# The same operations of a three-stage transformer kernel in other written orders on all engines, with other users of the PSUM banks and a begin of its own

### Which function is being tuned?

```python
x = x + 0.5 * _L0_ffn_ref(_layernorm(x), ...)     # two layers
x = x + _L0_attn_ref(_layernorm(x), ...)
x = x + 0.5 * _L0_ffn_ref(_layernorm(x), ...)     # two layers

def _layer(x, wqkv, qs, ksc, wo, lg, lb, w1, b1, w2, b2):
    h = shift_token(x)
    q, k, v = jnp.split(h @ wqkv, 3, axis=-1)     # then 8 heads of 64
    q = l2norm(q) * qs
    k = l2norm(k) * ksc
    q, k = rotary_xpos(q, k)
    o = local_attention(q, k, v)                  # window 64, one window back
    x = x + o @ wo
    h = shift_token(x)
    h = (h - mu) / jnp.sqrt(var + 1e-05) * lg + lb
    a, g = jnp.split(h @ w1 + b1, 2, axis=-1)
    x = x + (a * jax.nn.gelu(g, approximate=False)) @ w2 + b2
    return x
```

### What was edited?

The lists of operations of TensorE, VectorE, ScalarE and GpSimd are written in other orders, in the round and at the edges; each operation itself is the same. The bank table has other users in each bank, and the round is cut at another place in time (its turns are written t - 6 to t - 2 on TensorE, where they were t - 4 to t + 1), so `local` begins at round 7 instead of 6. `first_steps`, `into_attention`, `out_of_attention` and `last_steps` are other lists too. Shown are the bank table, the round of TensorE whole, and the first lines of `first_steps` of three engines (TensorE, VectorE, GpSimd); the rest of the diff is of the same kind.

```diff
--- before.py
+++ after.py
...
-ROUNDS = {0: (6, 32), 1: (38, 62)}
+ROUNDS = {0: (7, 32), 1: (39, 63)}
 ROTA = [
-    [("K1", 1), ("G0", 3), ("V1", 1), ("Q0", 0), ("O0", 2), ("S3", 1)],
-    [("P2", 3), ("P3", 3), ("O1", 3), ("NR", 1), ("W2", 3), ("P1", 2), ("Q1", 0), ("S2", 1), ("V1", 0)],
-    [("TK1", 2), ("WO", 2), ("LT", -1), ("S0", 1), ("VA", 2), ("K0", -1)],
-    [("S1", 2), ("G2", 3), ("TQ0", 1), ("K1", 0), ("NR", 0), ("P0", 1), ("TK0", 0)],
-    [("Q1", 1), ("LT", 0), ("V0", 1), ("TK1", 1), ("CE", 2)],
-    [("S0", 2), ("S2", 2), ("K0", 0), ("TQ1", 1), ("V0", 0), ("YT", 3), ("TQ0", 0)],
-    [("P1", 3), ("O0", 3), ("G1", 3), ("P0", 2), ("P2", 2), ("P3", 2), ("O1", 2), ("RS", 2)],
-    [("TQ1", 2), ("S3", 2), ("TK0", 1), ("S1", 1), ("Q0", -1)],
+    [("CE", 4), ("Q1", 3), ("S2", 4), ("P0", 4), ("TQ1", 3)],
+    [("S2", 5), ("YT", 5), ("TQ0", 4), ("S0", 4), ("O0", 5), ("S3", 4), ("TQ0", 3), ("Q1", 2)],
+    [("S3", 5), ("TK1", 4), ("P2", 5), ("G1", 4), ("LT", 1), ("S0", 3)],
+    [("O0", 6), ("K0", 3), ("S1", 4), ("NR", 3), ("K0", 2), ("TK1", 3)],
+    [("V0", 4), ("VA", 4), ("V1", 4), ("P1", 5), ("TQ1", 4), ("V0", 3), ("V1", 3), ("P1", 4), ("P2", 4)],
+    [("P3", 6), ("O1", 6), ("K1", 3), ("P3", 5), ("O1", 5), ("LT", 2), ("G2", 4), ("Q0", 2)],
+    [("P0", 5), ("TK0", 4), ("WO", 3), ("TK0", 3), ("S1", 3)],
+    [("NR", 4), ("RS", 4), ("Q0", 3), ("G0", 4), ("W2", 4), ("K1", 2)],
 ]
 BANK = {(name, lag % 2 if name not in OF_PAIRS else 0): b for b, users in enumerate(ROTA) for name, lag in users}
 FIRST_USERS = {
     0: [
...
@@ -807,421 +816,471 @@
             turn_ln(1)
             project(0, 0, K)
             project(0, 0, Q)
+            project(0, 0, V)
             project(0, 1, K)
-            project(0, 0, V)
             project(0, 1, Q)
             project(1, 0, K)
             project(1, 1, K)
+            project(0, 1, V)
             project(1, 0, Q)
+            turn(0, 0, K)
             project(1, 1, Q)
-            project(0, 1, V)
-            turn(0, 0, K)
             turn(0, 0, Q)
+            turn(0, 1, Q)
+            scores(0, 0)
+            project(1, 0, V)
             turn(0, 1, K)
-            scores(0, 0)
-            turn(0, 1, Q)
+            turn_ln(2)
+            project(1, 1, V)
             scores(0, 1)
-            turn_ln(2)
-            project(1, 0, V)
             turn_ln(3)
-            project(1, 1, V)
             project(2, 0, K)
+            project(2, 1, K)
...
         def local(phase):
             for s in range(*ROUNDS[phase]):
                 t = 2 * s
-                project(t - 1, 1, Q)
-                turn_p(t - 3, 1)
-                project(t - 1, 1, K)
-                turn(t - 2, 1, K)
-                turn_p(t - 3, 2)
-                scores(t - 2, 0)
-                values(t - 3, 0)
-                turn_p(t - 3, 3)
-                wo(t - 4)
-                turn(t - 2, 1, Q)
-                values(t - 3, 1)
-                to_gate(s - 3, 0)
-                scores(t - 2, 1)
-                to_gate(s - 3, 1)
-                wo(t - 3)
-                turn_ln(t)
-                to_gate(s - 3, 2)
-                to_up(s - 3, 0)
-                project(t - 1, 0, V)
-                to_up(s - 3, 1)
-                to_up(s - 3, 2)
-                project(t - 1, 1, V)
-                turn_ln(t + 1)
-                down(s - 3)
-                project(t, 0, K)
-                project(t, 0, Q)
-                turn(t - 1, 0, Q)
-                turn(t - 1, 0, K)
-                turn_p(t - 2, 0)
-                turn(t - 1, 1, K)
-                turn_p(t - 2, 1)
-                project(t, 1, K)
-                scores(t - 1, 0)
-                turn(t - 1, 1, Q)
-                turn_p(t - 2, 2)
-                project(t, 1, Q)
-                values(t - 2, 0)
-                turn_p(t - 2, 3)
-                center(s - 2)
-                project(t, 0, V)
-                values(t - 2, 1)
-                scores(t - 1, 1)
-                var(s - 2)
-                turn_y(s - 3)
-                project(t + 1, 0, K)
-                turn_p(t - 1, 0)
-                turn_rstd(s - 2)
-                project(t + 1, 0, Q)
-                project(t, 1, V)
-                turn(t, 0, K)
-                turn(t, 0, Q)
+                values(t - 6, 0)
+                turn_p(t - 6, 3)
+                project(t - 4, 0, V)
+                center(s - 4)
+                values(t - 6, 1)
+                scores(t - 5, 1)
+                var(s - 4)
+                project(t - 3, 0, K)
+                project(t - 4, 1, V)
+                turn_p(t - 5, 0)
+                turn_rstd(s - 4)
+                turn_y(s - 5)
+                project(t - 3, 1, K)
+                turn_p(t - 5, 1)
+                project(t - 3, 0, Q)
+                turn(t - 4, 0, K)
+                turn(t - 4, 0, Q)
+                project(t - 3, 1, Q)
+                turn(t - 4, 1, K)
+                scores(t - 4, 0)
+                wo(t - 6)
+                turn_p(t - 5, 2)
+                turn_p(t - 5, 3)
+                turn(t - 4, 1, Q)
+                values(t - 5, 0)
+                values(t - 5, 1)
+                to_gate(s - 4, 0)
+                to_gate(s - 4, 1)
+                project(t - 3, 0, V)
+                scores(t - 4, 1)
+                turn_ln(t - 2)
+                wo(t - 5)
+                project(t - 3, 1, V)
+                to_gate(s - 4, 2)
+                to_up(s - 4, 0)
+                to_up(s - 4, 1)
+                to_up(s - 4, 2)
+                project(t - 2, 0, K)
+                down(s - 4)
+                project(t - 2, 0, Q)
+                turn_p(t - 4, 0)
+                turn(t - 3, 0, K)
+                turn_p(t - 4, 1)
+                project(t - 2, 1, K)
+                turn(t - 3, 0, Q)
+                turn_ln(t - 1)
+                turn(t - 3, 1, Q)
+                turn(t - 3, 1, K)
+                turn_p(t - 4, 2)
+                project(t - 2, 1, Q)
...
@@ -2056,671 +2116,755 @@
 
         def first_steps():
             ln_stats(0)
-            ln_stats(1)
-            ln_stats(2)
             ln_scale(0)
             ln_rows(0)
+            ln_stats(1)
             y0_up(0)
-            ln_stats(3)
             ln_scale(1)
-            ln_stats(4)
             ln_rows(1)
-            ln_stats(5)
             y0_up(1)
             sum_squares(0, 0, K)
             sum_squares(0, 0, Q)
             sum_squares(0, 1, K)
-            rotate_cos(0, 0, Q)
-            rotate_sin(0, 0, Q)
             rotate_sin(0, 0, K)
+            rotate_sin(0, 1, K)
             rotate_cos(0, 0, K)
             rotate_cos(0, 1, K)
             sum_squares(0, 1, Q)
-            rotate_sin(0, 1, K)
+            root(0, 0)
+            rotate_sin(0, 0, Q)
+            root(0, 1)
+            rotate_cos(0, 0, Q)
+            root(0, 2)
             rotate_sin(0, 1, Q)
-            root(0, 0)
+            root(0, 3)
             rotate_cos(0, 1, Q)
-            root(0, 1)
-            root(0, 2)
...
@@ -4755,20 +4959,19 @@
             ln_root(1)
             rest_of_y(0, 0)
             rest_of_y(0, 1)
+            rest_of_y(1, 0)
+            rest_of_y(1, 1)
+            rotate_add(0, 0, K)
+            rotate_add(0, 1, K)
             rotate_add(0, 0, Q)
-            rotate_add(0, 0, K)
-            rest_of_y(1, 0)
-            ln_root(2)
-            ln_root(3)
-            ln_root(4)
-            rest_of_y(1, 1)
-            rotate_add(0, 1, K)
             rotate_add(0, 1, Q)
             normalise_qk(0, 0, K)
             normalise_qk(0, 0, Q)
+            normalise_qk(0, 1, Q)
             normalise_qk(0, 1, K)
             rotate_add(1, 0, K)
...
```

More of the change, by code:

```diff
@@ new lines, in local @@
+                down(s - 4)
[10 more added lines that the diff above has]
+                project(t - 2, 1, Q)
+                scores(t - 3, 0)
+        def into_attention():
+            values(TURN - 6, 0)
+            turn_p(TURN - 6, 3)
+            project(TURN - 4, 0, V)
+            center(PAIRS - 4)
+            values(TURN - 6, 1)
+            scores(TURN - 5, 1)
+            var(PAIRS - 4)
+            project(TURN - 3, 0, K)
+            project(TURN - 4, 1, V)
+            turn_p(TURN - 5, 0)
+            turn_rstd(PAIRS - 4)
+            turn_y(PAIRS - 5)
+            project(TURN - 3, 1, K)
+            turn_p(TURN - 5, 1)
+            project(TURN - 3, 0, Q)
+            turn(TURN - 4, 0, K)
+            turn(TURN - 4, 0, Q)
+            project(TURN - 3, 1, Q)
+            turn(TURN - 4, 1, K)
+            scores(TURN - 4, 0)
+            wo(TURN - 6)
+            turn_p(TURN - 5, 2)
+            turn_p(TURN - 5, 3)
+            turn(TURN - 4, 1, Q)
+            values(TURN - 5, 0)
+            values(TURN - 5, 1)
+            to_gate(PAIRS - 4, 0)
+            to_gate(PAIRS - 4, 1)
+            project(TURN - 3, 0, V)
+            scores(TURN - 4, 1)
+            wo(TURN - 5)
+            project(TURN - 3, 1, V)
```

(336 more changed lines are left out.)

3131 lines of the change are left out of this document (1501 added, 1630 removed), and 203 rows, old and new, of tables (FIRST_USERS, LAST_USERS).

### What does the profiler show before the change?

How to read it: one execution, slowest core, us unless ns; L and a number is a source line. 1 busy time by engine, 2 the same in 40 slices (tenths; PEclk the granted TensorE clock), 3 DMA queues, 4 the chain that set the end, 5 groups by cost and what they waited for, 6 DMA issues and landing times.

```text
span 2746.9 us, 80395 instructions
## 1 busy us (share of the span) xinstructions
PE 2663.2 (97%) x29432; PEld 2122.3 (77%) x29432; DVE 2372.5 (86%) x6140; ACT 2373.0 (86%) x7281; POOL 2114.2 (77%) x2121
## 2 busy tenths in 40 slices
PE   5999999999999999999999999999999999999998
PEld 3777777778788888886777777787778788888886
DVE  7998999988888888896778999999998888888884
ACT  4998999999999999996443999999999999999995
POOL 6888888889888888882102988888889888888883
PEclk9999999999999999999999999999999999999998
DMA  3111111111111111110000111111111111111111
GB/s 96 46 44 30 27 38 23 31 27 34 31 23 31 31 37 28 31 23 12 8 1 3 35 27 29 30 33 31 23 31 30 30 31 34 36 38 31 38 31 32
DMA packets 63811, 83.96 MB, mean 31 GB/s; under 512 B 11539, under 2 KB 30653, under 8 KB 63421
## 3 DMA queue, kind: packets, MB, share of 16 engines
q1 hardware_dynamic: 63420, 78.82, 12.5%
HBM read 11.67 MB, written 4.19 MB: 6 GB/s over the span
## 4 chain that ended last, share of the span: by engine, by line
PE 87%; DVE 7%; issue 3%; ACT 1%; POOL 1%; DMA 0%; SPq 0%; POOLq 0%; DVEq 0%; ACTq 0%
PE PS L633 9%; PE PS L617 8%; PE PS L583 8%; PE PS L607 8%; PE PS L574 7%; PE PS L576 6%; PE PS L710 6%; PE PS L575 6%; PE PS L691 3%; PE PS L599 3%; PE PS L693 2%; PE PS L692 2%; PE PS L775 2%; PE PS L678 2%; PE PS L647 2%
## 5 line engine op out<-in xcount | busy, mean ns | idle before, releaser
L3652 ACT ACTIVATE P<-PS,MX 128x128 f32<-128x128 f32 x2048 | 735.2, 402 | 31.9 <-DVE MX L1912 31.0
L4714 POOL TENSOR_TENSOR P<-P,RI 128x512 f32<-128x512 f32 x512 | 532.0, 1043 | 226.3 <-DVE RI L1918 226.2
L4678 POOL TENSOR_TENSOR T<-T,SQ 128x512 f32<-128x512 f32 x512 | 654.5, 1287 | 55.7 <-DVE SQ L1877 32.8
L4691 POOL TENSOR_TENSOR T<-T,RN 128x512 f32<-128x512 f32 x512 | 527.8, 1048 | 33.2 <-DVE RN L1906 32.9
L3652 ACT ACTIVATION_READ_ACCUMULATOR P<-PS,MX 128x1 f32 x2048 | 489.9, 240 | 0.0
L574 PE MATMUL PS<-WH,YH 128*128 128x512 f32 x768 | 365.5, 476 | 30.1 <-DVE RV L1955 13.9
L3607 ACT ACTIVATE SQ<-PS 128x512 f32<-128x512 f32 x512 | 334.9, 656 | 63.9 <-PE PS L576 39.5
L1869 DVE TENSOR_TENSOR T<-PS,TAB 128x512 f32<-128x512 f32 x512 | 347.8, 681 | 37.4 <-ACT SQ L3607 35.1
L3659 ACT COPY PT<-PS 128x512 f32<-128x512 f32 x512 | 317.7, 631 | 52.3 <-PE PS L617 47.6
L1912 DVE TENSOR_REDUCE MX<-PS 128x4 f32<-128x512 f32 x512 | 347.4, 681 | 11.0 <-PE PS L607 6.5
L1877 DVE TENSOR_TENSOR SQ<-PS,TAB 128x512 f32<-128x512 f32 x512 | 348.4, 682 | 4.1
(11 more groups left out here) (135 smaller groups left out, 6085.5 us busy)
## 6 DMA issues: line engine op xcount, KB each, us to landing
VP<-VP SPq DMA_DIRECT2D x480, 128.0 KB, 2.3
out_dram<-X SPq DMA_DIRECT2D x16, 256.0 KB, 2.6
X<-in_L_attn_x_dram SPq DMA_DIRECT2D x7, 512.0 KB, 4.5
SG<-in_L_ffn_w_dram SPq DMA_DIRECT2D x5, 341.0 KB, 2.9
SG<-in_L_ffn_wqkv_dram SPq DMA_DIRECT2D x4, 384.0 KB, 3.4
SGQ<-in_L_ffn_wqkv_dram SPq DMA_DIRECT2D x4, 256.0 KB, 3.5
X<-in_table_dram SPq DMA_DIRECT2D x2, 512.0 KB, 6.1
P<-in_L_ffn_wo_dram SPq DMA_DIRECT2D x2, 256.0 KB, 3.1
```

Source lines behind the costliest of these rows:

```text
L3652: ins = act.activation(P[:, g, p, :], PS[:, b, 128 * p:128 * p + 128], ACT.Exp, bias=MX[:, g, p:p + 1], accum_out=SM[:, g, p:p + 1])
L4678: pool.tensor_tensor(T1[:, k, :], T1[:, k, :], SQ[:, (2 * n + 1 - x) % 3, :], ALU.add).then_inc(added[x], 1)
L4691: pool.tensor_tensor(heads, heads, RN[:, t % 2, i, 8 * x:8 * x + 8].unsqueeze(2).broadcast_to([128, HEADS, DH]), ALU.mult).then_inc(scaled ...
L4714: pool.tensor_tensor(P[:, g], P[:, g], RI[:, g, :].unsqueeze(2).broadcast_to([128, NPAIR, 128]), ALU.mult).then_inc(p_scaled, 1)
```

### How long did it take before?

| what | before |
|---|---|
| median of 3 runs | 2749.38 us (2748.17 to 2749.87) |
| the profiled execution | 2748.73 us |
| its span, first to last instruction | 2746.9 us |
| instructions | 80395 |
| TensorE matmul busy | 2663.2 us (97%) |
| VectorE busy | 2372.5 us (86%) |
| ScalarE busy | 2373.0 us (86%) |
| GpSimd busy | 2114.2 us (77%) |
| mean granted TensorE clock | 0.993 |

### What was predicted before the run?

The prediction took TensorE to bound the kernel, with 84 us idle to win from. 2749 minus 10 us (steady waits) minus 4 us (beginning and attention crossing) gave 2735 us, range 2712 to 2762.

### Faster or slower?

Faster: a run takes 1.0% less time than it did.

The kernel after takes 2720.24 us (median of 4 runs, 2719.55 to 2721.96) against 2749.25 us for the kernel before on the same chip (2748.17 to 2749.87): a ratio of 0.9896, 95% interval 0.9879 to 0.9913. The forecast was 2735 us in a range of 2712 to 2762. The direction and the range hold; the gain is 29 us where 14 were forecast.

What follows compares the result with a forecast made beforehand.

Steps and rivals of the forecast that it cites:

- TensorE bounds the kernel, and only its idle time can be won: Whole kernel: TensorE busy 2663.2 of 2746.9 us, that work unchanged; new orders can win only its 84 us idle.
- Half of the steady waits go, minus 10 us: First local layer: half of TensorE's waits before projections or gate blocks (6.6 us in 390) go, minus 10 us.
- The transposes and the projection that needs them are spaced about as before: TensorE's round: a wo, a V projection and four gate blocks lie between layer norm transposes and their projection; no separate size.
- the statistics at the front of VectorE's list: VectorE's list starts with one layer norm statistics group instead of three; no separate size given.
- more work between projection and turn: New round gives the normalised heads more work between their projection and their turn; no separate size given.
- Minus 4 us for the begin and the crossing: Beginning and crossing into and out of attention: a few microseconds won, minus 4 us.
- The end should stay: Last steps of the kernel, with 12 us of TensorE idle time: no change expected.
- Down behind the last up block, and six users in bank 7, cost 0.5 us in all rounds: All 64 rounds wait 0.5 us: plus 22 us net, 2771 us at worst; slower by over 0.2% had chance 0.28.

Runs made afterwards that it cites:

- the first two: Old kernel with turn_ln ahead of wo, plus turn_p ahead of the K projection (2782.44 us), or var ahead of scores and add_eps earlier (2776.38 us).
- the third: Old kernel with turn_ln ahead of wo, var ahead of scores, and add_eps and root 8 to 11 ahead of row_max: 2757.08 us.

### Why the prediction had the direction and not the size

**The main cause.** Some 24 of the 29 us won come from the rounds of the first layer in each local phase, where TensorE was held up twice by the written order: a round went from 38.89 to 37.72 us. With two pairs of neighbours in TensorE's round put back in the new kernel, the layer norm transposes behind `wo` and the V projection straight behind the `var` whose PSUM bank it takes over, it took 2748.07 us, the time of the old kernel (2748.04), ratio 0.9999 with an interval of 0.9989 to 1.0008, against 2720.24 as written; its first-layer round was 38.77 us. The first alone took 2738.50, the second alone 2727.18. (The totals of the old kernel and of the one with both put back agree in part by chance: the latter keeps the better begin and loses at the crossing into attention and in the second layers. The rounds are the evidence.) In the other direction, moving the transposes ahead of `wo` in the old kernel and nothing else took it from 2748.24 to 2735.48 and its first-layer round to 38.28 us. So the late transposes are over half of the first layers' gain in both kernels; what makes the rest of it in the old one is not shown.

**"TensorE bounds the kernel, and only its idle time can be won": right in kind, too small in size.** The steady waits were read off the idle column as 6.6 us in 390 us, some 0.7 us per round, and the second layer, which hardly waits, was right as the floor. But a first-layer round became 1.17 us shorter. A matmul's recorded time overlaps the next one's: the projection matmuls are 0.39 to 0.40 us long and start 0.23 us apart, so a gap in the stream shows as idle time only beyond the overlap. Weight loads show more of it: in 250 to 640 us matmul busy time rose from 382.38 to 389.77 us (1.9%), that of the weight loads from 304.32 to 314.15 (3.2%), and the pace of the rounds by 3.1%. The two kernels with one pair put back bear it out: with matmul busy time the same in both (386.07 and 386.06 us), weight load busy time is 307.52 us (2.1% under the new kernel's) where the round is 2.3% longer, and 313.96 us (0.1% under) where it is 0.3% longer. The Trainium skill says in "Perfetto Trace Analysis", section "Identifying the Most-Contended Engine", that the matmul busy share is no good measure of how close TensorE is to its peak, because matmuls are pipelined, and to take the share of the weight loads, and the arithmetic done, instead; in these stretches, all at the full clock, the trace agrees.

**"Half of the steady waits go, minus 10 us": the step that failed.** The forecast read 10 us of idle time in the first layer of the first phase, some 20 in both, and took half of that as won, with no reason for the half. All of the waits went (6.6 us in 390 before, 0.2 after), and they were worth more than their idle time, 12 us in each first layer, 24 us in all: the lead of the new kernel over the old at the same `center`, an operation that runs once per round, grew from 8.5 to 20.6 us in the first local phase and from 12.5 to 24.8 us in the second.

**"The transposes and the projection that needs them are spaced about as before": looked at the wrong pair.** The wait is not the projection's for its own transposes but VectorE's. In a first-layer round of the old kernel VectorE stood 1.19 us before copying the transposes out, because the twelve matmuls of `wo` ran ahead of them; its gate operation came late by that, and with it a projection that takes over the gate's bank. In 250 to 640 us VectorE's idle time there was 11.5 us before and 0.5 after. The new order moves the transposes ahead of `wo`, which the forecast's count of blocks between transposes and projection did not see. It named two other causes, the statistics at the front of VectorE's list and more work between projection and turn; the first belongs to the begin alone, the second was not tried.

**"Minus 4 us for the begin and the crossing": too small for the one, of the wrong sign for the other, and near in sum by luck.** Together they came to nothing (8 us won, 8 given back), 4 us off. The begin won 8 us at the first `wo` (79.1 to 71.1 us). With VectorE's opening order alone in the old kernel the first transposes ran 10.0 us earlier, since they no longer stood behind statistics of rows that had not landed, the first `wo` 4.5 us earlier, and the time fell by 3.7 us. The crossing gave 8.1 us back, and 7.4 to 8.6 us in each of the three kernels made from the new one by putting pairs of TensorE's round back. What follows on it is read from the two traces and the bank tables, and no run isolates it: the attention stage writes its own transposes into bank 7, which in the old table is last used by scores and in the new one by `down` of the last pair. So in the old kernel attention's first transposes (L738) started at 1246.4 us, among the last pair's work, and in the new one (L747) at 1263.4, behind it and 1.70 us after TensorE ran out of work, until VectorE had read the result of that `down`. Weight loads of attention's transposes, old kernel and new:

```profile
L738 PEld LDWEIGHTS PS<-CST,T x64: 137/141/143, 1246.4 to 1469.2; 128*128 128x128 f32 x64
```

```profile
L747 PEld LDWEIGHTS PS<-CST,T x64: 138/141/143, 1263.4 to 1460.0; 128*128 128x128 f32 x64
```

The last pair's chain has nothing beside it to fill TensorE with: of 23.4 us (1240 to 1263.4) TensorE was busy for 16.74, and behind those gaps the granted clock stood at the lower of its two levels (1.2 GHz) for a part of them, 0.78 on average.

```profile
1240.00:1263.40 23.40, 16.74 (x55) 10.59 (x53) 8.32 (x13) 4.60 (x8) 4.50 (x4) 0.78 0.00 1
```

**"The end should stay": wrong by 4 us**, the lead grew from 24.8 to 28.8 us in the last steps; which order there did it was not tried.

**"Down behind the last up block, and six users in bank 7, cost 0.5 us in all rounds", the strongest way to a slower kernel: did not come.** The second-layer round is 37.57 us against 37.63. Only at the crossing does bank 7 cost something, by the reading above.

**What stays open.** Whether the wait for the bank of `var` was worth the other half in the old kernel. In the new one it is worth 0.11 us per round alone and 0.20 on top of the late transposes, 7 and 10 us of the whole. Three ways of removing it in the old kernel, on top of the transposes' swap, made it slower (2782.44, 2776.38 and 2757.08 us against 2735.48). There `var`, `add_eps`, the last steps of `root`, the transposes of P and `row_max` follow one another within 2.4 us (418.45 to 420.85), and each new order left a wait for another bank: that of `root` in the first two, that of a `scores` ahead of `var` in the third. Open too is why the late transposes cost 0.85 us per round in the new kernel and 0.61 in the old.

### What carries over to other kernels?

Where TensorE is full, look for the stretch whose round is longer than the next stretch's with the same work, and ask what the other engines wait for in it: here the wait that mattered was VectorE's for TensorE, and moving two transposes ahead of twelve matmuls was worth 13 of 2748 us. Put a short producer that another engine is waiting for ahead of a long block that nobody waits for, and try an operation of another bank between the last write of a bank and its next user. Here that was worth 7 us in the new kernel; in the old one the orders tried for it only moved the wait to another bank and cost 22 to 47 us. Measure a round by the distance of one instruction that it has once, not by idle time.

### What was not expected of the hardware?

TensorE's idle time was wrong in both directions as the price of a wait. In the new kernel with the layer norm transposes put back behind `wo`, TensorE was busy for 386.07 of 390 us, and with the V projection put back straight behind `var` for 386.06, the same idle time of 0.4 us per round, but the first cost 0.85 us per round and the second 0.11. The busy time of the weight loads told them apart (307.52 and 313.96 us, against 314.15 in the new kernel).

A gap of 1 us was enough to lose the full clock. Swaps of two neighbours moved this program by 13 us down and by 47 us up. In the slowest (in the old kernel, with the layer norm transposes ahead of `wo`, the first transposes of P ahead of the projection behind `var`) TensorE stood idle for 0.98 us in one place of each first-layer round and for hardly 0.1 us elsewhere (10.8 us in 390, 9.8 of them there). Behind 7 of 11 such gaps in the first phase (220 to 680 us) the granted clock fell from 2.4 to 1.2 GHz for a short stretch, 0.3 to 1.2 us after TensorE had resumed; behind the other 4 it did not. A round with such a stretch took 1.6 us longer than one without (40.2 against 38.6), more than the gap itself. In the old kernel, with gaps of 0.42 us at that place, the granted clock of 250 to 640 us was 1.00.

A later start in the begin is not yet a loss. With the lists of the begin unchanged and only a swap in the loops, the weight loads of the first `wo` started at 74.1 us instead of 71.1, in each of two such kernels, for a reason that was not found; by the third `center` (174.1 and 174.2 us against 174.1) nothing of it was left.
